# A two-layer graph kernel: the message table in DRAM replaced by on-chip sums over each step's own sorted edges, with centring and residual sums done by matmuls

### Which function is being tuned?

```python
def layer0(h, src, dst):                        # h = relu(layernorm(x))
    msg_sum = segment_sum(h[src], dst, N)
    deg = segment_sum(ones, dst, N)
    y = msg_sum / maximum(deg, 1) @ Wl.T + bl + h @ Wr.T
    return relu((y - y.mean(0)) * rsqrt(y.var(0) + 1e-5) * gamma + beta)

def layer1(h, src, dst):                        # h = relu(layernorm(x)) of the new x
    out = segment_sum(h[src] @ W + b, dst, N)
    return out / maximum(deg, 1)

x = x + layer0(relu(layernorm(x)), src, dst)
x = x + layer1(relu(layernorm(x)), src, dst)
```

### Which lines change?

There is no message table and no window load. A step reads a window of 640 sorted edges (5 tiles of 128) that starts at the first group of 16 edges that reaches its nodes, gathers all their sources itself, and sums them with selectors of which only a fixed band of nodes per tile is built (2,176 columns a step over the five tiles). The selector's value is the row's 1/std over the node's degree, so the sums come before the weight matrix: both are 96 x 1024, and the weights are applied to sums and own rows alike, in one accumulation. Own rows of layer 0 are centred, scaled and turned by a matmul with a diagonal of 1/std and a second one with the negated mean. In layer 1 the residual `x`, the turned own rows (through the identity) and the weighted sums are added in one PSUM accumulation. Indices and degrees are worked out in a new setup stage, and layers are unrolled in straight code; the general branch is separate.

```diff
-BLOCK = 2 * P
-BLOCKS = 4
-SUB = 2 * BLOCKS
...
-CH = 4
-EDGES = CH * P
...
+SUB = 8
+NODES = SUB * P
...
+CH = 5
+WINDOW = CH * P
+GROUP = 16
+BANDS = ((0, 368), (136, 656), (352, 960), (560, 1024), (808, 1024))
...
+                        def operands(u):
+                            i, half = divmod(u, 2)
+                            v.wait_ge(rstd_ready, i + 1)
+                            wait(v, x_ready, 2 * (u - 2) + 2)
+                            v.tensor_tensor(diag[u % 2][:, :, :], ident[:, :].unsqueeze(1).to_broadcast([P, SUB, P]),
+                                            rstd[i % 2][:, SRC + SUB * half:SRC + SUB * (half + 1)].unsqueeze(2).to_broadcast([P, SUB, P]),
+                                            ALU.mult).then_inc(diag_ready, 1)
+                            if fast:
+                                v.wait_ge(weight_ready, i + 1)
+                                wait(v, a_ready, 2 * (u - 2) + 2)
+                                for c in range(CH):
+                                    lo, hi = BAND_PARTS[c]
+                                    last = v.tensor_scalar(sel[u % 2][:, BAND_AT[c]:BAND_AT[c + 1]].rearrange("p (j n) -> p j n", j=SUB),
+                                                           iota[:, :, lo:hi], rel_col[:, u, c:c + 1],
+                                                           weight[i % 2][:, CH * half + c:CH * half + c + 1], ALU.is_equal, ALU.mult)
+                                last.then_inc(sel_ready, 1)
...
+                        def tail(u):
+                            save_x(u)
+                            if u:
+                                save_h(u - 1)
+                            if fast:
+                                save_a(u)
...
+                        def turn(u):
...
+                                for j in range(4 * k, 4 * k + 4):
+                                    a = SUB * half + j
+                                    o = ps_x[0:D, k, (j % 4) * P:(j % 4 + 1) * P]
+                                    pe.matmul(o, own[i % 3][:, a, :], diag[u % 2][:, j, :], start=True, stop=False)
+                                    last = pe.matmul(o, negmean[i % 2][:, SRC + a:SRC + a + 1].to_broadcast([P, D]), diag[u % 2][:, j, :],
+                                                     start=False, stop=True)
+                                last.then_inc(x_ready, 1)
...
+                        def product(u):
...
+                                for j in range(4 * k, 4 * k + 4):
+                                    o = ps_h[:, k, (j % 4) * D:(j % 4 + 1) * D]
+                                    pe.matmul(o, turned[u % 2][:, j * P:(j + 1) * P], wr[:, :], start=True, stop=False)
+                                    last = pe.matmul(o, agg[u % 2][:, j * P:(j + 1) * P], wl[:, :], start=False, stop=True)
+                                last.then_inc(ph_ready, 1)
...
+                        def gather_sums(u):
...
+                                for c in range(CH):
+                                    lo, hi = BAND_PARTS[c]
+                                    n = hi - lo
+                                    at = BAND_AT[c] + 4 * k * n
+                                    last = pe.matmul(ps_a[0:D, k, :].rearrange("d (j n) -> d j n", j=4)[:, :, lo:hi], z[i % 2][:, CH * half + c, :],
+                                                     sel[u % 2][:, at:at + 4 * n].rearrange("p (j n) -> p j n", j=4),
+                                                     start=c == 0, stop=c == CH - 1, skip_group_check=True)
+                                last.then_inc(a_ready, 1)
...
+                        for u in range(STEPS + 2):
+                            if u < STEPS:
+                                turn(u)
+                            if 0 <= u - 1 < STEPS:
+                                product(u - 1)
+                            if fast and u < STEPS:
+                                gather_sums(u)
+                            if 0 <= u - 2:
+                                square(u - 2)
...
+                        def combine(u):
+                            pe.wait_ge(xn_loaded[u % 4], 16 * (u // 4 + 1))
+                            for k in range(2):
+                                wait(pe, res_ready, 2 * (u - 1) + k + 1)
+                                pe.matmul(ps_o[:, k, 0:4 * D], ident[:, :], flat(xn[u % 4][:, 4 * k:4 * k + 4, :]), start=True, stop=False,
+                                          skip_group_check=True).then_inc(x_added, 1)
+                                pe.wait_ge(t_turned, 2 * u + k + 1)
+                                for j in range(4):
+                                    a = 4 * k + j
+                                    pe.matmul(ps_o[:, k, j * D:(j + 1) * D], turned[u % 2][:, a * P:(a + 1) * P], ident[0:D, 0:D],
+                                              start=False, stop=False, skip_group_check=True)
...
+                        turn(0)
+                        for u in range(STEPS):
+                            if u + 1 < STEPS:
+                                turn(u + 1)
+                            if fast:
+                                gather_sums(u)
+                            combine(u)
```

More of the change, by code:

```diff
@@ new lines @@
+GROUP = 16
+BANDS = ((0, 368), (136, 656), (352, 960), (560, 1024), (808, 1024))
+BAND_PARTS = tuple((lo // SUB, hi // SUB) for lo, hi in BANDS)
+BAND_AT = tuple(SUB * sum(hi - lo for lo, hi in BAND_PARTS[:c]) for c in range(CH + 1))
+SRC = 2 * CH
+LN0 = SRC + 2 * SUB
+ROW = 512
+ROWS = -(-E // ROW)
+FULL = 96
+GROUPS = ROW // GROUP
+assert ROWS == STEPS
+PIECE = 160
+PIECES = WINDOW // PIECE
+TABLE = 3168
+EPAD = (TABLE - 1) * GROUP + PIECE
+assert TABLE >= E // GROUP + (PIECES - 1) * PIECE // GROUP + 1
@@ L45 @@
 EPS = 1e-5
 FAR = float(1 << 20)
[L47 to L86, removed]
@@ L89, in wait @@
[L89 to L105, removed]
+GCH = ROW // P
+MSG = D + 2
+PER_LOAD = 7
+assert ROWS % PER_LOAD == 0
 @contextmanager
@@ L120, in stage, with wait, step_rows, flat @@
         nc.all_engine_barrier()
+def wait(eng, sem, value):
+    if value > 0:
+        eng.wait_ge(sem, value)
 def settle(eng, passed):
     eng.sem_inc(passed, 1)
[L129 to L141, removed]
+def step_rows(ap, t, parts=P):
+    return ap[t * NODES:t * NODES + parts * SUB, :].rearrange("(p j) d -> p (j d)", j=SUB)
+def flat(tile):
+    return tile.rearrange("p a d -> p (a d)")
 def gnn_kernel(nc, x, src, dst, wl_t, bl, wr_t, gamma, beta, w, b, out):
     h_dram = nc.dram_tensor("h_dram", [NPAD, D + 1], F32).ap()
[L147 to L150, removed]
+    xsrc_dram = nc.dram_tensor("xsrc_dram", [PAIRS, P, SRC * D], F32).ap()
+    edge_dram = nc.dram_tensor("edge_dram", [2, EPAD], I32).ap()
+    table_dram = nc.dram_tensor("table_dram", [TABLE, 2 * PIECE], I32).ap()
+    msg_dram = nc.dram_tensor("msg_dram", [ROWS, P, GCH * MSG], F32).ap()
+    agg_dram = nc.dram_tensor("agg_dram", [STEPS, D + 1, NODES], F32).ap()
     ctx = ExitStack()
@@ new lines, in _ @@
+                        pool.wait_ge(ident_ready, 1)
+                        pool.affine_select(out=ident[:, :], in_=ident[:, :], compare_op=ALU.not_equal, fill=1.0, base=0,
+                                           pattern=[[-1, P]], channel_multiplier=1).then_inc(ident_ready, 1)
+                        pool.wait_ge(table_saved, 32)
+                        pool.wait_ge(dve, START_READY)
+                        for i in range(PIECES):
+                            pool.indirect_dma_start(
+                                out=win[:, i, :, :].rearrange("s a e -> s (a e)"), out_offset=None, in_=table_dram,
+                                in_offset=bass.IndirectOffsetOnAxis(ap=start[:, i:i + 1], axis=0)).then_inc(win_loaded, 16)
@@ new lines, in _ @@
+                        v.wait_ge(counted, 1)
+                        then(v.tensor_scalar(start_f[:, :], piece_f[0:STEPS, :], ps_c[0:STEPS, 0, 0:1], None, ALU.add))
+                        then(v.tensor_copy(start[:, :], start_f[:, :]))
+                        then(v.memset(same[:, :], 0.0))
+                        then(v.memset(bad[:, :], 0.0))
+                        assert done[0] == START_READY
+                        v.wait_ge(win_loaded, 16 * PIECES)
+                        then(v.tensor_copy(src_f[:, :].rearrange("s (a e) -> s a e", e=PIECE), win[:, :, 0, :]))
@@ L437, in layer0 @@
-        def layer0(starts, tag):
+                        pe.wait_ge(consts, 4)
+                        pe.wait_ge(dve, 7)
+                        pe.matmul(ps_c[0:STEPS, 0, 0:1], under_row[:, :], ones[0:ROWS, 0:1], start=True, stop=True).then_inc(counted, 1)
+                        pe.wait_ge(ident_ready, 2)
+                        pe.wait_ge(dve, ROWS_READY)
+                        for i, rows in enumerate((src_f, rel_f, inv_f)):
+                            for c in range(CH):
+                                last = pe.transpose(ps[:, i, c * STEPS:(c + 1) * STEPS], rows[:, c * P:(c + 1) * P], ident[0:STEPS, 0:STEPS])
```

(229 more changed lines are left out.)

1414 lines of the change are left out of this document (615 added, 799 removed).

### What does the profiler show before the change?

How to read it: one execution, slowest core, us unless ns; L and a number is a source line. 1 busy time by engine, 2 the same in 40 slices (tenths; PEclk the granted TensorE clock), 3 DMA queues, 4 the chain that set the end, 5 groups by cost and what they waited for, 6 DMA issues and landing times. The chain is left out here.

```text
span 2124.4 us, 54081 instructions
## 1 busy us (share of the span) xinstructions
PE 1369.8 (64%) x12556; PEld 1194.4 (56%) x12556; DVE 1793.3 (84%) x5167; ACT 949.0 (45%) x3334; POOL 1327.9 (63%) x1121
## 2 busy tenths in 40 slices
PE   0188878888788888788635555555555555556554
PEld 0177777777777777777624444444444444445443
DVE  3578788878878778878459999999999999999998
ACT  0056556565656555665413333333333333334333
POOL 0256556565566555664267777777777777777764
PEclk9979999999999999999955555555555555555555
DMA  1157677677767677776438877877877877778777
GB/s 47 40 172 222 192 219 212 200 212 203 212 196 216 195 206 207 217 207 199 132 77 237 229 227 223 238 224 219 234 227 222 235 224 229 229 216 238 226 222 216
DMA packets 567714, 430.04 MB, mean 202 GB/s; under 512 B 52936, under 2 KB 529340, under 8 KB 567263
## 3 DMA queue, kind: packets, MB, share of 16 engines
q10 hardware_dynamic: 314736, 283.05, 43.8%
q1 hardware_dynamic: 227566, 105.37, 18.8%
q0 software_dynamic: 25088, 38.79, 7.6%
HBM read 278.87 MB, written 148.13 MB: 201 GB/s over the span
## 5 line engine op out<-in xcount | busy, mean ns | idle before, releaser
L537 POOL DMA_INDIRECT gathered<-in_x,idx x392 | 392.5, 1001 | 364.6 <-DVE idx L563 218.6
L936 POOL DMA_INDIRECT h_src<-h_dram,idx x392 | 419.9, 1071 | 239.6 <-DVE x_src L980 142.5
L1187 PE MATMUL ps_t<-ident,centred 128*96 128x128 f32 x392 | 106.6, 427 | 444.4 <-DVE centred L1044 444.4
L1187 PEld LDWEIGHTS ps_t<-ident,centred 128*96 128x96 f32 x392 | 62.7, 188 | 474.7 <-DVE centred L1044 395.6
L1177 PE MATMUL ps_a<-win,sel 128*64 128x97 f32 x3136 | 299.3, 370 | 20.3 <-DVE sel L1036 20.3
L749 PE MATMUL ps_m<-weights,turned_x 96*128 96x96 f32 x2352 | 289.2, 281 | 0.0
L772 PE MATMUL ps_t<-ident,centred 128*96 128x128 f32 x1176 | 193.0, 302 | 140.9 <-DVE centred L640 125.8
L1177 PEld LDWEIGHTS ps_a<-win,sel 128*64 128x64 f32 x3136 | 243.4, 220 | 69.9 <-issue 69.0
L749 PEld LDWEIGHTS ps_m<-weights,turned_x 96*128 96x128 f32 x2352 | 282.4, 199 | 0.1
L1102 ACT ACTIVATE agg<-ps_a,inv_deg 128x96 f32<-128x96 f32 x784 | 202.3, 340 | 166.6 <-DVE x_own L1050 118.9
L720 ACT ACTIVATE turned_x<-ps_t 96x512 f32<-96x512 f32 x294 | 169.9, 592 | 225.5 <-PE ps_t L772 224.6
(11 more groups left out here) (122 smaller groups left out, 2337.3 us busy)
## 6 DMA issues: line engine op xcount, KB each, us to landing
win<-msg_dram SPq DMA_DIRECT2D x1568, 64.0 KB
msg_dram<-msg ACTq DMA_DIRECT2D x196, 256.0 KB, 4.4
h_dram<-h ACTq DMA_DIRECT2D x98, 388.0 KB, 5.4
h_own<-h_dram ACTq DMA_DIRECT2D x98, 388.0 KB
own<-in_x ACTq DMA_DIRECT2D x97, 384.0 KB
x_own<-in_x ACTq DMA_DIRECT2D x97, 384.0 KB, 4.4
result<-x_own ACTq DMA_DIRECT2D x97, 384.0 KB
xsrc_dram<-gathered ACTq DMA_DIRECT2D x98, 192.0 KB, 3.7
```

Of the source, the lines that this page charges most:

```text
L537: pool.indirect_dma_start(out=gathered[s.slot][:, c, :], out_offset=None, in_=x, in_offset=bass.IndirectOffsetOnAxis(ap=idx[s.slot][:, c:c ...
L936: pool.indirect_dma_start(out=gathered[s.slot][:, c, :], out_offset=None, in_=h_dram, in_offset=bass.IndirectOffsetOnAxis(ap=idx[s.slot][: ...
```

### How long did it take before?

| what | value |
|---|---|
| median of 3 runs | 2116.07 us (2114.67 to 2121.76) |
| span of the profiled execution | 2124.4 us |
| busy: TensorE matmul / weight load | 1369.8 us (64%) / 1194.4 us (56%) |
| busy: VectorE | 1793.3 us (84%) |
| busy: ScalarE | 949.0 us (45%) |
| busy: GpSimd | 1327.9 us (63%) |
| DMA moved | 430.04 MB, mean 202 GB/s |

### Did it help?

Run time went up by 5.3%.

The change makes the kernel slower: 2228.97 us (median of 4 runs, 2228.57 to 2229.48) against 2118.61 us (4 runs, the three above and a fourth, 2114.67 to 2121.76), a ratio of 1.0526 with a 95% interval of 1.0507 to 1.0544. The profiled execution has a span of 2227.0 us, 102.6 us more than the one of before.

The account below looks back on a forecast made before the run. The prediction took TensorE to bound both layers: steps of 13.0 and 10.5 us, 98 x 23.5 = 2303 us, plus an unchanged 135 for setup, batch norm and ends, gave 2440 us, range 2340 to 2570.

Parts of the forecast that it names:

- TensorE would bound both layers: Both layers: TensorE sets the step, 12.5 us of matmuls in layer 0 and 10 in layer 1; other engines stay below.
- VectorE, put at 6 to 8 us a step: Steps of the changed kernel: VectorE's work estimated at 6 to 8 us, below TensorE's.
- the 4 to 5% for clock dips and waits: Both layers: allowance added to TensorE's matmul sums, making the steps 13.0 and 10.5 us.
- The 0.94 of layer 0: TensorE's clock in layer 0's busy stage before the change; expected to hold near that in both layers after it.
- layer 1 would leave the half clock: Layer 1: TensorE's clock would be near 0.94 rather than the 0.51 of before.
- the prices of the matmul groups: TensorE, both layers: about 0.87 to 0.9 ns per column and pass, two passes each; steps of 12.5 and 10 us.
- an unchanged 135: Outside the steps of both layers: setup, batch norm and ends would still take 135 us.
- the 9.9: Layer 0 before the change: step time in us, from 4243 TensorE instructions in 500 us at 84 a step.
- The way to the other side: Both layers: matmuls pack 20% below the prices, steps 10.5 and 8.5 us, total 1997 us; faster given 5%.

### Why the prediction had the direction right and the size wrong

The forecast was 2440 us (2340 to 2570), slower; measured were 2229 us, slower, but under the range.

**Main cause of the outcome.** The change turned a kernel that shared its limit between VectorE and TensorE into one that TensorE bounds alone, and in layer 0 it gave TensorE 12.08 us a step without gaps, where the whole step had been 9.45 and TensorE's groups in it 7.48. Of the 4.60 us that these grew by, 2.13 are selector sums (1.55 to 3.68), 1.69 the turning (1.80, with gathered rows and a wait of 0.40 in it, to 3.49) and 0.78 the products (2.77 to 3.55). Own rows of layer 0 were centred on VectorE and turned by transposes before, one instruction each in the trace; after the change two full float32 matmuls a tile do it, 16 a step in 3.49 us. Layer 0 grew by 230 us; the start, the batch-norm gap and layer 1 together gave 128 back. With the centring alone put back on VectorE, and all else as changed, the kernel took 1980.93 us: 248 us less than the changed kernel's 2228.97 and some 6% under the kernel before. So the centring alone decides on which side of the kernel before the time falls, though the selector sums grew by more; no run tested a cheaper form of those. That the time is TensorE's and not VectorE's was shown from the other side: with most of the selector building left out, VectorE had 350 us less to do and the time stayed at 2229.07 us.

**That TensorE would bound both layers: right.** TensorE was busy for all of a window in each layer (150 to 600 us and 1300 to 2150 us of the profile), and 984 selector columns fewer a step and layer took 321 us off, where their matmul time is 326. The other engines stay under the stream, as forecast: VectorE, put at 6 to 8 us a step, took slightly less, 5.9 in layer 0 (220.78 of 450 us, times 12.08) and 5.4 in layer 1 (484.57 of 850, times 9.41).

**The steps that failed are two terms of the sum; the mechanism held. The first is the 4 to 5% for clock dips and waits.** The forecast took 12.5 and 10 us of matmuls to 13.0 and 10.5, 98 us in 98 steps. Nothing of the kind was there: the granted clock was 1.00 in both windows and TensorE idle for no part of them. The 0.94 of layer 0 before belonged to an engine that was idle for 87 of that stretch's 500 us, 57 of them waiting on VectorE's centring of gathered rows; a stream that never waits on another engine didn't inherit it. That layer 1 would leave the half clock was right: 0.51 before, 1.00 after, when the engine ahead of it no longer starved it.

**The second is the prices of the matmul groups, 3.5% too high in layer 0 and 6% in layer 1.** The steps were summed as 12.5 and 10 us and are 12.08 and 9.41, 99 us in 98 steps. In the selector sums a column costs 1.69 ns (3.68 us by 2176), or 0.85 ns per pass, against the 0.87 to 0.9 taken. Products took 0.222 us against 0.231; the price came from 12 products in 2.77 us, whose last start is 0.2 us before the next group's, where the others are 0.11 us apart. The worst was the transpose: 0.150 us from a stretch of twelve, 0.110 (0.88 us for 8) in the step after the change. The older stretch held a wait. It is seen in the weight-load rows of the kernel before in that same stretch (idle time and its releaser in brackets):

```profile
602.62 0.39 PEld L772 LDWEIGHTS ps_t<-ident,centred 128*96 128x96 f32 x4 [1.80 <-issue]
...
603.41 0.93 PEld L772 LDWEIGHTS ps_t<-ident,centred 128*96 128x96 f32 x8 [0.40 <-DVE centred L642]
```

Four transposes ran, then 0.40 us passed until VectorE had centred the own rows; with that off, 12 take about 1.40 us, or 0.117 each. A group's line merged the wait into its length.

The terms close the sum: 98 us of allowance, 99 us of prices, and 14 us of setup, batch norm and ends (taken as an unchanged 135, measured as 2227.0 less 98 x 21.49, or 121) are the 211 us between the forecast's sum, 2438, and the profiled 2227.

That the 135 came so near is luck. It was what 98 steps of 9.9 and 10.4 us left of the span before, and the 9.9 was a misreading: instructions were counted over 100 to 600 us, where the first steps don't have all their groups yet. The starts of the turning give steps of 9.45 and 10.20 us, so setup, batch norm, filling and ends took some 199 us before; the change brought them to 121.

**The way to the other side** was that long streams pack 20% tighter than the prices. They did pack tighter, by 3 to 6% (0.85 ns a column and pass in the sums), far from enough.

**What stays argued.** Layer 1's gain of 91 us goes with VectorE's relief from 96% to 57% busy; that TensorE bounds it afterwards was shown by leaving two of five tiles out of the sums; that VectorE bounded it before is read from the profile and was not tested by a run.

### What carries over to other kernels?

When a change moves work from one engine to another, write down the receiving engine's step as a sum of groups from start to start, and compare it with the whole step of before, not with that engine's share: here 12.08 us of matmuls met a step of 9.45 us. Price groups only from stretches without a wait in them (the weight-load rows show it), and add no allowance for waits or clock where the sum says that the engine will have no idle time: here neither cost anything in the steady steps. A matmul that only moves or scales data pays the full float32 price for it; centring on VectorE, which was busy 49% of layer 0, and a plain transpose cost TensorE 0.87 us a step instead of 3.49.

### What did the runs show of the hardware that was not expected?

In streams without gaps a float32 matmul took its time by the larger of its two column counts: 96 stationary columns (the operand loaded as weights) and 128 moving ones took 0.218 us, 128 and 96 took 0.222, 96 and 97 took 0.170 (1.36 us for 8). The selector sums, whose moving side is the larger, take 1.69 ns a column at the granted clock of 1.00, which is the 2.4 GHz level, so about four clock periods (1.67 ns). The Trainium skill's page "FP8 and Floating Point Precision", section "TensorE Precision Notes", says that true FP32 takes four passes through the array; the measured column agrees. A transpose of 128 columns took 0.110 us, half of the matmul of the same shape (0.218).

Matmuls with 64 stationary columns don't follow this. The selector sums of the kernel before used them in pairs, which write to the two halves of the output's partitions (first and last start in us; two instructions are one matmul):

```profile
L779 PE MATMUL ps_g<-h x16: 246/248/249, 604.4 to 605.7; 128*96 128x97 f32 x16
...
L763 PE MATMUL ps_a<-win,sel x32: 247/247/297, 608.6 to 609.9; 128*64 128x97 f32 x32
```

Sixteen of them took as long as eight with 96 stationary columns, 1.3 us from first to last start at the same 97 moving columns. The change gave this up: its sums use 96 or 97 stationary columns and 2176 moving ones a step. That the pairing is what halves the time was not tested by a run.

Over 850 us of matmuls back to back the granted clock stayed at 1.00, while before the change it stood at the lower level, near 0.5, for the whole of layer 1, where TensorE was idle for more than 40% of the time.

A VectorE addition of two 128 x 768 operands took three times as long in most of its steps beside GpSimd's arithmetic as without it. Two stretches of layer 1 of the kernel before (start, length, group):

```profile
1131.49 2.90 DVE L1050 TENSOR_TENSOR x_own<-x_own,agg 128x768 f32<-128x768 f32 x1
...
1131.88 1.69 POOL L951 TENSOR_TENSOR h_own<-h_own,bn 128x768 f32<-128x768 f32 x1
...
1133.64 1.94 POOL L954 TENSOR_TENSOR h_own<-h_own,bn 128x576 f32<-128x576 f32 x1
...
2115.88 0.95 DVE L1050 TENSOR_TENSOR x_own<-x_own,agg 128x768 f32<-128x768 f32 x1
```

The first one overlaps two GpSimd operations and takes 2.90 us; the last, at the end where GpSimd had finished its own, takes 0.95. Of the 98 additions of this kind all but one fall in line: the 62 that run beside all of the first operation and 0.75 us of the second take 2.89 to 2.91 us, 24 that overlap less of them 1.57 to 2.08, and 12 take 0.95 to 0.96, eleven of which overlap no arithmetic of GpSimd (three of them a gather); the one out of line overlaps 0.58 us of it. At 0.95 us each they would have been 93 us of VectorE's time instead of 240, an estimate from these durations, in the layer that VectorE filled to 96%. After the change GpSimd does no arithmetic and the like operation on 960 elements takes 1.16 us (median of 49). The Trainium skill's "GPSIMD Engine Reference", section "1. Specifications", lists GpSimd's SBUF interfaces as shared with VectorE, in contention when VectorE reads two SBUF inputs. The durations agree with that, but no run here took GpSimd's arithmetic away alone.
